# Softmax over nodes by halves of 32 graphs inside phase 1, and no barrier before phase 2

### What is the reference?

```python
# x: (64, 128, 256), adj: (64, 128, 128); layer norm ahead of every layer
qk = X @ Wqk; q, k = jnp.split(qk, 2, axis=-1); v = X @ Wv           # layer 1
agg = jnp.einsum('bij,bjd->bid', adj, k * mask[:, :, None])
w = inv_scale * mask * jnp.einsum('bid,bid->bi', q, agg)
x = x + softmax(w, axis=1)[:, :, None] * v                           # over the nodes of each graph
gate_logits = softmax(x @ W_gate + b_gate)                           # layer 2: 8 experts, dense
adapted = gate_logits - sigmoid(x @ W_thr + b_thr) * MAX_THRESHOLD
x = x + weighted sum over the experts of (x @ W_exp[e] + b_exp[e])
# layer 3: three graph convolutions; layer 4: a routed MLP, tokens sorted by expert
```

### Which lines change?

The barrier and its function go. The 64 columns are put through the softmax in two halves: the first among graphs 36 to 43 of phase 1, the second among steps 0 to 5 of phase 2. `w` and the shares are turned into free columns of the banks that `turn` and `turn_a` use anyway. Graph 0's loads, sum, norm and turn stand between graphs 60 and 63 in each engine's order, with waits on counts of semaphores in place of the barrier. Phase 1's buffers, which lay over those of phase 2, lie over those of the routed MLP instead. At the start the one-hot rows of the routing are made behind graph 0 rather than ahead of it, and the copies of the biases on ScalarE stand ahead of graphs 8 to 11 rather than behind them.

```diff
-        def phase_end(eng, k):
-            eng.drain().then_inc(sem("phase_done"), 1)
-            eng.wait_ge(sem("phase_done"), ENGINES * k)
...
 # SyncE
-            for n in range(B - 4, B):
-                load_and_stash(Graph(n, n // 2, n % 2))
...
-            phase_end(sp, 1)
+            load_and_stash(Graph(B - 4, B // 2 - 2, 0))
+            load_and_stash(Graph(B - 3, B // 2 - 2, 1))
             for n in range(2):
+                sp.wait_ge(sem(f"stashed{n}"), 16)
                 load2(Graph(n, 0, n))
+            load_and_stash(Graph(B - 2, B // 2 - 1, 0))
+            load_and_stash(Graph(B - 1, B // 2 - 1, 1))
...
 # ScalarE
-            fours_of_graphs(act, both, 8, HIGH_FROM)
             act.wait_ge(sem("bias_in"), 16 * 7)
...
+            fours_of_graphs(act, both, 8, HIGH_FROM)
...
+            def exp_half(h):
+                act.wait_ge(sem("wneg_ready"), h + 1)
+                nc.scalar.activation(wrow[:, :], wturned[:, :], ACT.Exp, bias=wneg[:, 0:1],
+                                     accum_out=wsm[:, :]).then_inc(sem("wexp_ready"), 1)
...
+            both(Graph(B - 4, B // 2 - 2, 0))
+            both(Graph(B - 3, B // 2 - 2, 1))
             act.wait_ge(sem("p_ready"), 1)
             scale_v(Graph(0, 0, 0))
+            both(Graph(B - 2, B // 2 - 1, 0))
             scale_v(Graph(1, 0, 1))
+            both(Graph(B - 1, B // 2 - 1, 1))
             hi_a(Graph(0, 0, 0))
+            second(Graph(B - 1, B // 2 - 1, 1))
             gate_exp(Graph(0, 0, 0))
...
 # VectorE
-            dve.wait_ge(sem("route_in"), 16)
-            indices = step_done(nc.vector.tensor_copy(ri_f[:, :], ri_i[:, :]))
...
             both(Graph(0, 0, 0))
+            one_hot()
+            both(Graph(1, 0, 1))
             keep_totals()
             keep_below()
-            both(Graph(1, 0, 1))
...
+            def mask_half(h):
+                dve.wait_ge(sem("w_column"), (h + 1) * HB)
+                cols = slice(h * HB, (h + 1) * HB)
+                nc.vector.scalar_tensor_tensor(out=w_all[:, cols], in0=w_all[:, cols], scalar=INV,
+                                               in1=mask_all[:, cols], op0=ALU.mult, op1=ALU.mult).then_inc(
+                    sem("w_kept"), 1)
+
+            def copy_rows(src):
+                nc.vector.tensor_copy(wturned[:, :], src).then_inc(sem("w_copied"), 1)
...
+            both(Graph(36, 18, 0))
+            mask_half(0)
+            both(Graph(37, 18, 1))
+            both(Graph(38, 19, 0), between=first_rows)
+            max_half(0)
+            both(Graph(39, 19, 1))
+            both(Graph(40, 20, 0))
+            share_half(0)
+            both(Graph(41, 20, 1))
+            both(Graph(42, 21, 0), between=first_shares)
...
-            dve.wait_ge(sem("p_ready"), 1)
+            both(Graph(B - 4, B // 2 - 2, 0))
+            both(Graph(B - 3, B // 2 - 2, 1))
+            both(Graph(B - 2, B // 2 - 1, 0), ahead=1)
             stats_a(Graph(0, 0, 0))
+            keep_column(Graph(B - 4, B // 2 - 2, 0))
+            low_first(LAST)
+            dve.wait_ge(sem("agg_done"), B - 1)
             norm_a(Graph(0, 0, 0))
+            dot(Graph(B - 3, B // 2 - 2, 1))
+            keep_column(Graph(B - 3, B // 2 - 2, 1))
+            dot(PENULT)
+            keep_column(PENULT)
             low_a(Graph(0, 0, 0))
+            stats_a(Graph(1, 0, 1))
...
             gate_start(Graph(0, 0, 0))
+            dot(LAST)
             gate_end(Graph(0, 0, 0))
-            stats_a(Graph(1, 0, 1))
+            keep_column(LAST)
+            mask_half(1)
...
 # TensorE
+            def turn_columns(to, h):
+                pe.wait_ge(sem("w_kept"), h + 1)
+                nc.tensor.transpose(to[0:HB, D:D + P], w_all[:, h * HB:(h + 1) * HB], ident[:, :])
+
+            def turn_shares(to, h):
+                pe.wait_ge(sem("prow_ready"), h + 1)
+                nc.tensor.transpose(to[:, D:D + HB], prow[:, :], ident[0:HB, 0:HB])
...
-            products(Graph(B - 1, B // 2 - 1, 1))
-            pe.wait_ge(sem("w_kept"), 1)
-            nc.tensor.transpose(bank[0][0:B, 0:P], w_all[:, :], ident[:, :]).then_inc(sem("w_turned"), 1)
...
-            phase_end(pe, 1)
...
             turn_a(Graph(0, 0, 0))
+            products(LAST)
+            pe.wait_ge(sem("gate_split"), 1)
             gate(Graph(0, 0, 0))
+            pe.wait_ge(sem("experts_split"), CHUNKS)
             experts(Graph(0, 0, 0), 0, 0)
+            pe.wait_ge(sem("w_dotted"), B)
+            pe.wait_ge(sem("agg_kept"), B)
             step(Graph(0, 0, 0), b1=False, b2=False)
+            pe.wait_ge(sem("gnn_split"), 3 * KD)
+            step(Graph(1, 0, 1), b2=False, columns=True)
+            for n in range(2, 5):
+                step(Graph(n, n // 2, n % 2))
+            step(Graph(5, 2, 1), shares=True)
```

More of the change, by code:

```diff
@@ L33 @@
 MAX_THRESHOLD = 0.25
-ENGINES = 5
 TINY = 1e-30
@@ L180, in build @@
         texp_i = sb("texp_i", [P, TILES], I32)
[L183 to L191, removed]
         x1 = [sb(f"x1_{i}", [P, D]) for i in range(2)]
@@ L237, in build @@
         sidx = sb("sidx", [P, TOP], I32)
[L238 to L243, removed]
+        wmx = sb("wmx", [B // 2, 1])
+        wneg = sb("wneg", [B // 2, 1])
+        wrow = sb("wrow", [B // 2, P])
+        wturned = sb("wturned", [B // 2, P])
+        wsm = sb("wsm", [B // 2, 1])
+        wrc = sb("wrc", [B // 2, 1])
+        prow = sb("prow", [B // 2, P])
         late = ExitStack()
@@ L270, in build @@
         cmp_t = sb("cmp_t", [P, 2 * TILES * ME], F32, setup)
+        phase1 = ExitStack()
+        adjin = [sb(f"adjin{i}", [P, P], F32, phase1) for i in range(2)]
+        adjTm = [sb(f"adjTm{i}", [P, P], F32, phase1) for i in range(2)]
+        agg_sb = [sb(f"agg_sb{i}", [P, D], F32, phase1) for i in range(2)]
+        mv_hi = sb("mv_hi", [P, KD * 2 * D], F32R, phase1)
+        mv_lo = sb("mv_lo", [P, KD * 2 * D], F32R, phase1)
+        xa = [sb(f"xa{i}", [P, D], F32, phase1) for i in range(4)]
+        st = [sb(f"st{i}", [P, D + P], F32, phase1) for i in range(4)]
+        phase1.close()
         setup.close()
@@ L531, in store_sum @@
                 sp.dma_start(out[bass.ds(t, 1)].rearrange("o p d -> (o p) d"), fo[:, :]).then_inc(sem("fo_out"), 16)
+            load_and_stash(Graph(B - 4, B // 2 - 2, 0))
+            load_and_stash(Graph(B - 3, B // 2 - 2, 1))
             for n in range(2):
+                sp.wait_ge(sem(f"stashed{n}"), 16)
                 load2(Graph(n, 0, n))
+            load_and_stash(Graph(B - 2, B // 2 - 1, 0))
+            load_and_stash(Graph(B - 1, B // 2 - 1, 1))
+            for n in range(2):
                 load_adj(Graph(n, 0, n))
+            stash(Graph(B - 4, B // 2 - 2, 0))
+            stash(Graph(B - 3, B // 2 - 2, 1))
+            for n in range(2, 4):
+                sp.wait_ge(sem(f"stashed{n}"), 16)
+                load2(Graph(n, 1, n - 2))
+            stash(Graph(B - 2, B // 2 - 1, 0))
+            stash(Graph(B - 1, B // 2 - 1, 1))
+            sp.wait_ge(sem("experts_split"), CHUNKS)
+            sp.wait_ge(sem("p_ready"), 1)
             load_w1(0)
             load_w2(0)
-            load2(Graph(2, 1, 0))
-            load2(Graph(3, 1, 1))
+            for i in range(4):
+                sp.wait_ge(sem(f"stashed{i}"), 16 * (B // 4))
             for n in range(2):
@@ L647, in _ @@
                 norm_rstd(pool, LNA, "a", n)
-            phase_end(pool, 1)
             def split_agg(l, g):
@@ L868, in _ @@
                 nc.scalar.copy(t[rows, :], brow_raw[rows, :]).then_inc(sem("bias_hi"), 1)
+            fours_of_graphs(act, both, 8, HIGH_FROM)
             act.wait_ge(sem("experts_in"), 16 * E)
             fours_of_graphs(act, both_and_weights, HIGH_FROM, HIGH_FROM + CHUNKS)
[L871 to L876, removed]
+            fours_of_graphs(act, both, HIGH_FROM + CHUNKS, 36)
+            def exp_half(h):
+                act.wait_ge(sem("wneg_ready"), h + 1)
+                nc.scalar.activation(wrow[:, :], wturned[:, :], ACT.Exp, bias=wneg[:, 0:1],
+                                     accum_out=wsm[:, :]).then_inc(sem("wexp_ready"), 1)
+            for n in range(36, 40):
+                both(Graph(n, n // 2, n % 2))
+            exp_half(0)
+            fours_of_graphs(act, both, 40, B - 4)
             def gate_exp(g):
@@ L1019, in _ @@
             step(Graph(1, 0, 1), b2=False)
-            second_pair(step)
+            step(Graph(2, 1, 0))
+            exp_half(1)
+            step(Graph(3, 1, 1))
             pairs_of_graphs(act, step, 4, BEFORE - 4)
@@ L1110, in keep_column, with both @@
                 nc.vector.tensor_copy(w_all[:, bass.ds(g.n, 1)], wcol[g.par][:, :]).then_inc(sem("w_column"), 1)
-            def both(g, ahead=2):
+            def both(g, ahead=2, between=None):
                 if not isinstance(g.n, int) or g.n >= 3:
                     keep_column(g.plus(-3))
+                if between is not None:
+                    between()
                 low_first(g)
```

(130 more changed lines are left out.)

### What does the profiler show before the change?

How to read it: one execution, slowest core, us unless ns; L and a number is a source line. 1 busy time by engine, 2 the same in 40 slices (tenths; PEclk the granted TensorE clock), 3 DMA queues, 4 the chain that set the end, 5 groups by cost and what they waited for, 6 DMA issues and landing times.

```text
span 1128.8 us, 27307 instructions
## 1 busy us (share of the span) xinstructions
PE 1081.5 (96%) x6941; PEld 958.5 (85%) x6941; DVE 878.4 (78%) x2580; ACT 556.6 (49%) x1571; POOL 617.6 (55%) x951
## 2 busy tenths in 40 slices
PE   6889995999999998999999999999999999999997
PEld 5667774788888888999999998888888888888886
DVE  4787774888888885777788856888888888888883
ACT  4566662344434447777777863434343434343332
POOL 2454331366666656676777763555555556555432
PEclk8999997999999999999999999999999999999997
DMA  6666754122122224767777651222222222222100
GB/s 164 204 195 214 231 192 154 31 76 74 60 72 77 77 80 143 249 224 236 235 231 235 221 172 44 63 68 67 71 67 81 69 64 77 67 70 71 50 21 22
DMA packets 134532, 135.99 MB, mean 120 GB/s; under 512 B 16492, under 2 KB 120392, under 8 KB 134472
## 3 DMA queue, kind: packets, MB, share of 16 engines
q1 hardware_dynamic: 129752, 126.10, 35.3%
q0 software_dynamic: 3072, 8.39, 2.2%
q10 hardware_dynamic: 1648, 0.80, 0.3%
HBM read 97.10 MB, written 38.14 MB: 120 GB/s over the span
## 4 chain that ended last, share of the span: by engine, by line
PE 79%; DVE 9%; issue 4%; POOL 3%; DMA 2%; ACT 2%; SPq 1%; POOLq 0%; DVEq 0%; ACTq 0%
PE bank L89 20%; PE bank L91 20%; PE bank L90 20%; PE bank L1692 8%; DVE msplit L1486 2%; PE bank L1707 2%; PE bank L1607 2%; PE bank L1637 1%; PE bank L1648 1%; DVE msplit L1493 1%; PE bank L1588 1%; DMA wraw<-in_L_ffn_w_dram 1%; POOL rstd L366 1%; DVE mxn L373 1%; DVE stats L353 1%
## 5 line engine op out<-in xcount | busy, mean ns | idle before, releaser
L89 PE MATMUL bank<-wsplit,xT_lo 128*128 128x512 f32 x512 | 209.2, 409 | 0.9 <-ACT my L997 0.9
L90 PE MATMUL bank<-wsplit,xT_hi 128*128 128x512 f32 x512 | 203.5, 397 | 0.0
L91 PE MATMUL bank<-wsplit,xT_hi 128*128 128x512 f32 x512 | 203.4, 397 | 0.0
L1385 DVE SCALAR_TENSOR_TENSOR even<-bank,gw,even 128x256 f32<-128x256 f32 x320 | 152.9, 478 | 27.8 <-PE bank L91 24.0
L654 POOL TENSOR_TENSOR aT_lo<-aT,aT_hi 128x256 fp32r<-128x256 f32 x126 | 93.8, 745 | 139.9 <-ACT aT L904 138.8
L737 POOL TENSOR_TENSOR h_lo<-hf,h_hi 128x512 fp32r<-128x512 f32 (+1 forms) x92 | 141.2, 1558 | 22.7 <-ACT hf L991 22.3
L899 ACT CAST aT_hi<-bank 128x256 fp32r<-128x256 f32 x190 | 71.2, 375 | 130.6 <-PE bank L1692 128.4
L363 POOL TENSOR_SCALAR veps<-mv 128x1 f32<-128x1 f32 x128 | 28.8, 225 | 165.1 <-DVE mv L357 165.1
L91 PEld LDWEIGHTS bank<-wsplit,xT_hi 128*128 128x128 f32 x512 | 96.8, 189 | 23.2
L89 PE MATMUL bank<-gnn_hi,aT_lo 128*128 128x256 f32 x384 | 109.2, 284 | 0.9 <-DVE aT_lo L1326 0.9
L89 PE MATMUL bank<-mT,msplit 128*128 128x256 f32 (+1 forms) x368 | 104.5, 284 | 5.4 <-issue 3.5
(11 more groups left out here) (217 smaller groups left out, 3207.5 us busy)
## 6 DMA issues: line engine op xcount, KB each, us to landing
wraw<-in_L_ffn_w_dram SPq DMA_DIRECT2D x92, 512.0 KB, 4.6
kept<-st SPq DMA_DIRECT2D x64, 192.0 KB, 1.9
xa<-in_x_dram SPq DMA_DIRECT2D x64, 128.0 KB, 2.1
vin<-kept SPq DMA_DIRECT2D x64, 128.0 KB, 2.1
xin<-in_x_dram SPq DMA_DIRECT2D x64, 128.0 KB, 2.2
out_dram<-xo SPq DMA_DIRECT2D x64, 128.0 KB
routed_x<-zeros SPq DMA_DIRECT2D x22, 256.0 KB, 2.2
adjin<-in_adj_dram SPq DMA_DIRECT2D x64, 64.0 KB, 2.0
```

Source lines behind the costliest of these rows:

```text
L89: pe.matmul(out, lhs_lo, rhs_hi, start=first, stop=False)
L90: pe.matmul(out, lhs_hi, rhs_lo, start=False, stop=False)
L91: return pe.matmul(out, lhs_hi, rhs_hi, start=False, stop=last)
L1385: nc.vector.scalar_tensor_tensor(out=dst[:, :], in0=bank[EXPERT_BANK[c]][:, h * D:(h + 1) * D], scalar=gw[g.par][:, e:e + 1], in1=start[:, ...
```

### How fast was the old version?

| what | value |
| --- | --- |
| time, median of 3 runs | 1128.34 us (1127.29 to 1130.87) |
| the profiled execution's own time | 1130.56 us |
| its span in the profile | 1128.8 us |
| mean granted TensorE clock | 0.978 of full speed |
| TensorE busy | 1081.5 us (96%) |
| VectorE, ScalarE, GpSimd busy | 878.4, 556.6, 617.6 us |
| the chain that ended last, by engine | PE 79%, DVE 9%, issue 4%, POOL 3%, DMA 2%, ACT 2% |

### What happened to the run time?

The edit saved 1.4% of the run time.

| what | before | after |
| --- | --- | --- |
| time, median | 1128.48 us (1127.29 to 1130.87, 4 runs) | 1112.05 us (1110.77 to 1114.24, 4 runs) |
| the profiled execution's own time | 1130.56 us | 1112.87 us |
| its span | 1128.8 us | 1111.1 us |
| mean granted TensorE clock | 0.978 | 0.998 |

The ratio is 0.9855, with a 95% interval of 0.9837 to 0.9873: 16.4 us faster by the medians.

What follows compares the result with a forecast made beforehand. TensorE's waits at the seam between graph 63 and step 0 were taken as the limit; 15 us there plus 1.5 at the start minus 1 for the half softmaxes gave 15.5 us, so 1113 us, range 1108 to 1119.

Steps and rivals of the forecast that it cites:

- The seam gives back 15 us, as 25.4 us become about 10.: From graph 63's last product to step 0's last expert product: 25.4 us shrink to about 10, giving back 15 us.
- the wait for the gate's chain: Behind graph 63: TensorE still waits about 2 us for gate(0)'s chain over VectorE and ScalarE.
- Two small terms of the 10 us: Work left behind graph 63: graph 0's turn at 0.4 us and 24 expert products at 0.23 us each, 5.6 us.
- TensorE runs near the lower level there.: From 180 to 200 us: mean granted clock 0.57, near 1.2 GHz; expert products last 0.63 instead of 0.39 us.
- The two half softmaxes cost perhaps 1 us.: The two half softmaxes add perhaps 1 us on TensorE and VectorE, in stretches bound elsewhere.
- 1.5 us at the start from the one-hot rows, nothing from the bias copies.: At the start: one-hot rows and their index wait move behind graph 1's norm, gaining 1.5 us; bias copies gain nothing.
- The strongest way to the other side: Interleaved graphs stall in-order engines, TensorE's clock falls, longer code starves engines: 15 us lost, 1133 us; chance of slower 0.04.

### Why was the prediction right?

The main cause: graph 0's chain over five engines now runs beside graphs 60 to 63, and TensorE no longer stands and waits for it. From the turn of graph 63's rows to the turn of step 1's gate on TensorE (the seam) it took 30.41 us before and 15.97 us after, 14.4 us of a gain of 16.4 (1128.48 to 1112.05 us; ratio 0.9855, 0.9837 to 0.9873). TensorE idled for 13.1 us of the seam before and for 3.3 after; its work there took 17.3 us before and 12.7 after, at a granted clock of 0.72 and of 1.00. Windows over the seam, before and after (length, busy us of PE, PEld, DVE, ACT, POOL, granted clock, DMA share, GB/s):

```profile
172.70:203.11 30.41, 17.31 (x63) 12.66 (x63) 13.23 (x55) 6.77 (x23) 4.51 (x9) 0.72 0.42 136
```

```profile
172.58:188.55 15.97, 12.66 (x60) 9.61 (x61) 11.76 (x50) 5.53 (x20) 3.81 (x8) 1.00 0.65 214
```

Before, graph 0's rows were turned 11.05 us behind the last product of graph 63: 3.9 us passed until the load was issued, 2.7 us until ScalarE scaled `v`, and 4.4 us went to the sum, the statistics, the root and the norm.

Three parts of the gain were told apart by undoing some of the change, each read from its trace:

| kernel | the seam | time | the kernel before, measured beside it |
| --- | --- | --- | --- |
| the kernel before | 30.41 us | 1128.48 us | |
| softmax halves taken out of the seam, barrier put back | 28.82 us | 1125.82 us | 1128.48 us |
| and no barrier, loads early, graph 0 behind graph 63 | 23.57 us | 1121.31 us | 1128.48 us |
| and graph 0 between graphs 60 and 63: the whole change | 15.97 us | 1112.05 us | 1128.48 us |

By these traces taking the softmax out of the seam is worth 1.6 us there, doing without the barrier and its late loads 5.2 us, interleaving 7.6 us. The first figure is the least certain: two other traces whose seam is that of before took 29.1 and 29.9 us. Up to the turn of graph 0's rows, where such traces agree within 0.2 us, it is 1.4 us. Of the last figure 4.1 us are waits and 3.5 us work that the higher clock made shorter. The times of these kernels include the moves at the start, which alone took the kernel to 1126.33 us.

Point by point:

- **The seam gives back 15 us, as 25.4 us become about 10.** Right in mechanism and size. From the last product of graph 63 to the last expert product of step 0 it is 9.7 us, and the wait for the gate's chain, put at about 2 us, is 1.69 us. Two small terms of the 10 us were off and offset each other: graph 0's turn, 0.4 us, now lies ahead of graph 63's last products, and 27 expert products run up to that point, not 24, since three are graph 1's. Since graph 0's turn stands there, the part from graph 63's turn to its last product grew by 1.1 us, and from graph 63's turn on the gain is 14.4 us.
- **TensorE runs near the lower level there.** Right, but the prediction did not part the clock from the waits. With products added in all waits of the kernel before, so that the clock stayed at 1.00, step 0 took 8.06 us instead of 10.28 and the kernel 1125.07 us instead of 1127.67 (ratio 0.9979, 0.9964 to 0.9994). So some 2 to 3 us of the seam are the clock's while the waits are left as they were; the waits are the larger part. The Trainium skill, TensorE: Matmul & The Clock Gate, section "Terms", puts the penalty at the time spent throttled times the share of clock pulses held back; a mean of 0.57 over 20 us is 17 us at half rate, an estimate of 8.6 us by that page. The trace does not agree: TensorE was idle for 9.4 of those 20 us, and 2.6 us were measured (0.7 to 4.1 by the interval).
- **The two half softmaxes cost perhaps 1 us.** Right: +0.6 us from graph 32 to 44, and +0.3 us in the step that turns the second shares (10.51 for 10.19 us). Another +0.4 us from 44 to 63 is the interleaving's: with it undone the stretch took 43.24 us, as before.
- **1.5 us at the start from the one-hot rows, nothing from the bias copies.** The term that failed, though the sum held, which is luck. Graph 1's rows were turned earlier, as forecast (14.49 for 15.90 us), but the one-hot products then stood on TensorE behind graph 0's products at the lower clock, graph 1's products waited 0.65 us for what VectorE made of them, and graph 3 was turned at 22.92 instead of 22.79 us: nothing was left. The bias copies were worth 0.5 to 1.0 us: with only these moved, graph 8 to graph 20 took 34.26 us instead of 35.28. Before, VectorE waited 1.57 us for the copies and did its own 1.1 us of splitting right behind, and TensorE stood for 2.50 us; moved, the copies and the split hit different graphs, and TensorE waits 1.25 and 0.97 us. Half of the 1.0 us is the clock's, which fell behind the wait of 2.50 us; in a trace where it held, the stretch took 34.77 us with the copies at their old place. I had taken it that a wait which moves costs the same at its new place. With both moves alone the kernel took 1126.33 us, 2.1 us less than before (0.2 to 3.6 by the interval), of which the traces place only this much.
- **The strongest way to the other side,** an in-order engine that stalls between the interleaved graphs: the waits on TensorE from graph 60 to graph 63's products are 0.18 and 0.65 us, and the granted clock stays at 1.00. Steps 0, 1 and 2 took 7.88, 9.40 and 10.20 us, where they took 10.28, 9.49 and 10.20, so the longer code did not starve the engines there either. It did not come.

The rest, 3.1 us between the two profiled executions, lies behind the seam and is not put down to the change: in the last stretch, which holds the same code, the clock had fallen in the trace before and not in the one after. By its own time the profiled execution of before lies 2.1 us over its median. Without that rest the two traces place 14.6 us of the 16.4; where the other 1.8 us lie is open.

### What carries over to other kernels?

When a barrier stands between two phases, count what the first item of the second phase needs from each engine in turn, not the barrier: here the softmax was the smallest part (1.6 us), the barrier with its late loads cost 5.2 us, and a chain of short operations over five engines cost 7.6 us, 4.1 us in waits and 3.5 us in work that ran slower behind them. The chain is hidden by placing its pieces in each engine's order between the last items of the phase before, and the price was 0.4 us. Where two short serial jobs wait on each other's engine at one point, moving one of them to another item can gain even if its own wait stays as long (here 0.5 to 1.0 us).

### What did the runs show of the hardware?

- The clock answers to work that nobody needs: 54 added products that nothing reads made the kernel 2.6 us faster (ratio 0.9979, 0.9964 to 0.9994); 39 made no measurable difference (1.0004, 0.9989 to 1.0019), and there the clock fell in the short waits behind them (1.19, 0.92, 1.50 us). In the rows the expert products of 512 columns follow each other every 0.43 or every 0.23 us, which is 1.2 or 2.2 columns per ns, and no other spacing holds for long. The Trainium skill, TensorE: Matmul & The Clock Gate, section "What's actually happening", names two rates, 1.2 and 2.4 GHz. The trace agrees on two levels and on the lower rate; at the upper level the spacing is some 10% longer than 2.4 columns per ns would give.
- The same wait is not followed by the same clock every time. At one place in phase 1 TensorE stood still for 2.50, 2.51 and 2.51 us in three traces; behind it the products lasted 0.63 us in two of them and 0.39 in the third, and the stretch around it took 35.28, 35.29 and 34.77 us.
- The clock is a large part of the difference between executions of the same code. The stretch from step 1's gate to the end took 921.2 to 925.7 us in eight traces, though the programs hardly differ there. In the three traces in which the last 17 us ran at a mean granted clock of 0.55 to 0.66 it took 924.1 to 925.7 us, in the four at 0.99 or 1.00 921.6 to 923.7 us, and in one at 0.87 921.2 us; what makes the other 2 us is open. The windows of the kernel before and of the changed one from a like point to the end show it: the same 61 TensorE instructions, 3.7 us apart.

```profile
1108.00:1128.80 20.80, 12.92 (x61) 11.11 (x59) 4.77 (x12) 3.58 (x11) 2.96 (x5) 0.63 0.06 19
```

```profile
1094.00:1111.10 17.10, 9.22 (x61) 7.55 (x60) 4.72 (x12) 3.65 (x11) 2.93 (x5) 1.00 0.07 24
```

- The record of the granted clock can lack its beginning: in the changed kernel's trace the window from 10 to 20 us says 1.00, while products of 512 columns there last 0.63 us and follow each other every 0.43 us. At the edge of a trace the durations decide.
